# Recurrence of a linear-memory layer: far slope rows accumulated by TensorE from diagonal matrices

### What does this kernel compute?

```python
def _ln2(M):
    mu = jnp.mean(M, axis=(-2, -1), keepdims=True)
    var = jnp.mean((M - mu) ** 2, axis=(-2, -1), keepdims=True)
    return (M - mu) * jax.lax.rsqrt(var + EPS_LN)

def step(M, kv):
    k_t, v_t = kv
    v_pred = jnp.einsum('bf,bfd->bd', k_t, M)
    surprise = jnp.linalg.norm(v_t - v_pred, axis=-1, keepdims=True)
    delta = k_t[:, :, None] * v_t[:, None, :]
    M = M + eta_c[None, :, None] * surprise[:, :, None] * delta
    return (_ln2(M), None)
M, _ = jax.lax.scan(step, M0, (kT, vT))
```

### Which lines change?

Rows 8 to 15 of the slopes are no longer updated by VectorE in steps 0 to 6. VectorE multiplies the identity by `w` of steps 0 to 3, and later of 4 and 5, into 4x4 diagonal matrices. TensorE adds up in bank 7 the start value of those rows, the spread of `lin`, and the six products of a diagonal matrix with the table. ScalarE copies the 80 sums to `slope` in step 6, and VectorE adds the term of step 6 itself in step 7. At the border the spread of rows 0 to 7 moves behind the first clamp, that of rows 8 to 15 (columns from 9 on) behind the first quadratic term. ScalarE's scaling of the memory moves from steps 6 to 9 to steps 5, 7, 8 and 9.

```diff
-    EARLY = 4
+    NEAR, BY_PE, HANDED = 8, 6, (4, 6)
+    MEM_STEPS = (5, 7, 8, 9)
...
+            def far_rows(c):
+                pe.wait_ge(slope_parts, parts_of(c) + 3)
+                cells = (CH - NEAR) * (NU - NEAR - 1)
+                far = banks[7][0:B, 0:cells]
+                pe.matmul(far, ident[0:B, 0:B], far_slopes(c), start=True, stop=False)
+                if c >= 1:
+                    pe.matmul(far.rearrange("p (t u) -> p t u", t=CH - NEAR)[:, :, 0:CH - NEAR - 1], of_sequence[:, :],
+                              spread[:, NEAR:CH, NEAR + 1:CH], start=False, stop=False)
+                for u in range(BY_PE):
+                    if u == HANDED[0]:
+                        pe.wait_ge(slope_parts, parts_of(c) + 4)
+                    m = pe.matmul(far, w_diag[:, u, :], far_cells(c, u), start=False, stop=(u == BY_PE - 1))
+                m.then_inc(slope_out, 1)
...
-                    for part, (bank, steps) in enumerate(((banks[7], slice(0, EARLY)), (banks[5], slice(EARLY, CH)))):
-                        pe.wait_ge(spread_made, 2 * (c - 1) + part + 1)
-                        pe.matmul(bank[0:B, 0:(steps.stop - steps.start) * CH], of_sequence[:, :],
-                                  spread[:, steps, :].rearrange("p t u -> p (t u)"), start=True, stop=True).then_inc(lin_done, 1)
+                    pe.wait_ge(slope_parts, parts_of(c) + 1)
+                    pe.matmul(banks[7][0:B, 0:NEAR * CH], of_sequence[:, :], spread[:, 0:NEAR, :].rearrange("p t u -> p (t u)"),
+                              start=True, stop=True).then_inc(slope_out, 1)
...
                     pe.matmul(banks[3][0:F, 2 * B:3 * B], ones[0:B, :], rho_diag[:, :], start=True, stop=True).then_inc(rho_out, 1)
+                far_rows(c)
...
                 def turn_slopes(u):
-                    s = slope[:, half, u + 1:CH, 2 * u + 3:NR:2]
+                    end = NEAR if u <= BY_PE else CH
+                    s = slope[:, half, u + 1:end, 2 * u + 3:NR:2]
...
+                def hand_over(lo, hi):
+                    shape = [B, hi - lo, B]
+                    tt(w_diag[:, lo:hi, :], w[:, 0, lo:hi].unsqueeze(2).to_broadcast(shape),
+                       ident[0:B, 0:B].unsqueeze(1).to_broadcast(shape), ALU.mult).then_inc(slope_parts, 1)
+                def take_far_back():
+                    dve.wait_ge(slope_kept, 2 * c + 1)
+                    s = far_slopes(c)
+                    counted(stt(s, far_cells(c, BY_PE), w[:, 0, BY_PE:BY_PE + 1], s, ALU.mult, ALU.add))
+                    dve.wait_ge(scan_chain, done)
...
-                    spread_out(0, EARLY).then_inc(spread_made, 1)
-                    spread_out(EARLY, CH).then_inc(spread_made, 1)
...
                 clamp(0, p_0)
                 square_at = done
                 if c >= 1:
+                    dve.wait_ge(scan_chain, lin_at)
+                    spread_out(0, NEAR, 0)
...
                 add_square(0, done)
                 dve.wait_ge(slope_ready, c + 1)
                 if c >= 1:
-                    dve.wait_ge(lin_kept, 2 * c - 1)
+                    spread_out(NEAR, CH, NEAR + 1)
+                    dve.wait_ge(slope_kept, 2 * c)
                 for t in range(CH):
                     add_linear(t)
...
-                    if t == 0 and c >= 1:
-                        dve.wait_ge(lin_kept, 2 * c)
+                    if t == BY_PE + 1:
+                        take_far_back()
                     turn_slopes(t)
+                    if t == HANDED[0] - 1:
+                        hand_over(0, HANDED[0])
+                    if t == HANDED[1] - 1:
+                        hand_over(*HANDED)
...
+                    if t == BY_PE:
+                        act.wait_ge(slope_out, 2 * c + 1)
+                        act.activation(far_slopes(c), banks[7][0:B, 0:(CH - NEAR) * (NU - NEAR - 1)].rearrange(
+                            "p (t u) -> p t u", t=CH - NEAR), ACT.Copy).then_inc(slope_kept, 1)
-                    if t == 6 and c >= 1:
+                    if t == 4 and c >= 1:
                         act.wait_ge(rho_out, c)
...
-                    if 6 <= t < 6 + B and c >= 1:
-                        scale_memory(t - 6)
+                    if t in MEM_STEPS and c >= 1:
+                        scale_memory(MEM_STEPS.index(t))
```

More of the change, by code:

```diff
@@ L176, in seq_postln_kernel @@
             lin = sb("lin", [P, CH], scope=A)
+            w_diag = sb("w_diag", [B, BY_PE, B], scope=A)
             spread = sb("spread", [P, CH, CH], scope=A)
@@ L257, in seq_postln_kernel @@
             sem, "tabs_in tabs_made tabs_sent old_done old_kept prods_made squared base_done half_turn_done turned".split())
-        kv_prods_done, products_done, spread_made, lin_done, lin_kept, scan_chain, y_made, w_made, T_made, tau_made = map(
-            sem, "kv_prods_done products_done spread_made lin_done lin_kept scan_chain y_made w_made T_made tau_made".split())
+        kv_prods_done, products_done, slope_parts, slope_out, slope_kept, scan_chain, y_made, w_made, T_made, tau_made = map(
+            sem, "kv_prods_done products_done slope_parts slope_out slope_kept scan_chain y_made w_made T_made tau_made".split())
         partial_made, slope_ready, rescaled, rho_inverted, rho_made, rho_out, rho_kept, mem_scaled, wT_done, wT_kept = map(
@@ L332, in rows_landed, with parts_of, far_cells, far_slopes @@
             return (c // 2 + 1) * 3 * B * 16
+        def parts_of(c):
+            return 4 * c - 2
+        def far_cells(c, u):
+            j0, nt, nu = Z_TILES[u // GROUP]
+            first = Z_AT[u // GROUP] + (u - j0) * nt * nu
+            z = now[0:B, c % 2, first:first + nt * nu].rearrange("p (t u) -> p t u", t=nt)
+            return z[:, NEAR - j0:nt, NEAR - j0:nu]
+        def far_slopes(c):
+            return slope[:, c % 2, NEAR:CH, 2 * NEAR + 3:NR:2]
         def of(b):
@@ L794, in _ @@
                     pe.wait_ge(mem_scaled, c)
-                    pe.wait_ge(lin_kept, 2 * c)
                     for b in range(B):
@@ L807, in _ @@
                     m.then_inc(cross_done, 1)
-                    if c >= 1:
-                        pe.wait_ge(lin_kept, 2 * c)
                     for b in range(B):
@@ L1413, in turn_slopes @@
                 def turn_slopes(u):
-                    s = slope[:, half, u + 1:CH, 2 * u + 3:NR:2]
+                    end = NEAR if u <= BY_PE else CH
+                    s = slope[:, half, u + 1:end, 2 * u + 3:NR:2]
                     j0, nt, nu = Z_TILES[u // GROUP]
                     first = Z_AT[u // GROUP] + (u - j0) * nt * nu
-                    z = now[0:B, half, first:first + nt * nu].rearrange("p (t u) -> p t u", t=nt)[:, u + 1 - j0:nt, u - j0:nu]
+                    z = now[0:B, half, first:first + nt * nu].rearrange("p (t u) -> p t u", t=nt)[:, u + 1 - j0:end - j0, u - j0:nu]
                     counted(stt(s, z, w[:, 0, u:u + 1], s, ALU.mult, ALU.add))
+                def hand_over(lo, hi):
[7 more added lines that the diff above has]
+                    dve.wait_ge(scan_chain, done)
                 dve.wait_ge(tab_in[half], landed(c))
@@ L1426, in _, with spread_out @@
                     counted(stt(lin[:, :], lin_tab[:, half, CH:2 * CH], banks[1][:, CH:CH + 1], lin_part[:, :], ALU.mult, ALU.add))
[L1428 to L1431, removed]
+                def spread_out(lo, hi, first):
+                    shape = [P, hi - lo, CH - first]
+                    tt(spread[:, lo:hi, first:CH], lin[:, lo:hi].unsqueeze(2).to_broadcast(shape),
+                       lin_tab[:, half, 2 * CH + first:3 * CH].unsqueeze(1).to_broadcast(shape), ALU.mult).then_inc(slope_parts, 1)
                 p_0, minus_q = level[:, 0:1], level[:, 1:2 * CH:2]
                 if c >= 1:
-                    dve.wait_ge(scan_chain, done)
-                    spread_out(0, EARLY).then_inc(spread_made, 1)
-                    spread_out(EARLY, CH).then_inc(spread_made, 1)
+                    lin_at = done
                     p_0, minus_q = banks[2][0:B, 0:1], banks[2][0:B, CH:2 * CH]
@@ L1826, in _ @@
                     if t == 0 and c >= 1:
[L1827 to L1830, removed]
+                        act.wait_ge(slope_out, 2 * c)
+                        act.activation(slope[:, half, 0:NEAR, 1:2 * CH:2], banks[7][0:B, 0:NEAR * CH].rearrange("p (t u) -> p t u", u=CH),
+                                       ACT.Copy).then_inc(slope_kept, 1)
                     if t < CH - 1:
```

### Where does the old version spend its time?

How to read it: one execution, slowest core, us unless ns; L and a number is a source line. 1 busy time by engine, 2 the same in 40 slices (tenths; PEclk the granted TensorE clock), 3 DMA queues, 4 the chain that set the end, 5 groups by cost and what they waited for, 6 DMA issues and landing times.

```text
span 1511.3 us, 27962 instructions
## 1 busy us (share of the span) xinstructions
PE 1058.0 (70%) x8088; PEld 679.3 (45%) x8088; DVE 1050.3 (69%) x5190; ACT 824.3 (55%) x2598; POOL 357.9 (24%) x363
## 2 busy tenths in 40 slices
PE   7998998998989995044455455545554554389997
PEld 3665665665657774022222222222222222158995
DVE  3555555556544553899999999999999999954444
ACT  3655565655633442166666666666666666643652
POOL 3765675776740010000000000000000000004214
PEclk9999999999999996555555555555555555579999
DMA  4000000000000113150000000000000000001211
GB/s 176 1 2 1 1 2 1 1 2 1 2 7 1 38 39 76 40 186 9 7 9 8 8 7 9 8 8 8 8 8 7 9 8 9 3 1 55 86 54 52
DMA packets 54984, 36.19 MB, mean 24 GB/s; under 512 B 31392, under 2 KB 50728, under 8 KB 54064
## 3 DMA queue, kind: packets, MB, share of 16 engines
q1 hardware_dynamic: 52336, 30.94, 7.1%
q0 software_dynamic: 1536, 3.15, 0.7%
q10 hardware_dynamic: 960, 0.31, 0.2%
HBM read 18.91 MB, written 13.97 MB: 22 GB/s over the span
## 4 chain that ended last, share of the span: by engine, by line
DVE 44%; PE 11%; issue 4%; DMA 1%; ACT 1%; DVEq 0%; SPq 0%; ACTq 0%; POOLq 0%; POOL 0%
DVE level L1213 13%; DVE partial L1213 8%; DVE slope L1213 8%; DVE step_w L1213 5%; DVE y L1213 5%; PE bank L1001 2%; PE bank L961 2%; PE bank L1016 2%; PE bank L972 2%; DVE spread L1210 1%; PE bank L848 1%; DVE prods L1213 1%; DVE xw L1489 1%; DVE lin L1213 1%; DVE x_rows L1213 0%
## 5 line engine op out<-in xcount | busy, mean ns | idle before, releaser
L487 POOL TENSOR_SCALAR probs<-probs,row_stats 128x512 f32<-128x512 f32 (+3 forms) x256 | 273.8, 1085 | 146.4 <-DVE row_stats L1226 146.3
L1824 ACT ACTIVATE w<-level,y 4x2 f32<-4x2 f32 x512 | 151.2, 295 | 197.7 <-DVE y L1213 181.2
L1712 ACT ACTIVATE probs<-masked,row_stats 128x512 f32<-128x512 f32 (+3 forms) x256 | 141.5, 554 | 168.2 <-DVE row_stats L1119 167.4
L1837 ACT ACTIVATE tau<-w,partial,slope 4x1 f32<-4x1 f32 x480 | 185.1, 386 | 51.8 <-DVE partial L1213 10.0
L821 PE MATMUL bank<-kg_all,mem 64*128 64x32 f32 x248 | 59.3, 400 | 174.2 <-ACT mem L1813 174.2
L525 POOL TENSOR_TENSOR rho<-level,neg_half 4x1 f32<-4x1 f32 x1 | 0.5, 538 | 716.6 <-DVE level L1484 716.6
L1213 DVE SCALAR_TENSOR_TENSOR slope<-now,w,slope 4x270 f32<-4x270 f32 (+14 forms) x480 | 149.9, 312 | 0.5 <-issue 0.5
L1213 DVE SCALAR_TENSOR_TENSOR level<-slope,w,partial 4x36 f32<-4x36 f32 (+15 forms) x512 | 117.1, 229 | 28.5 <-ACT slope L1829 5.8
L821 PEld LDWEIGHTS bank<-kg_all,mem 64*128 64x128 f32 x248 | 55.1, 324 | 177.4 <-ACT mem L1813 177.4
L1213 DVE SCALAR_TENSOR_TENSOR partial<-now,step_w,level 4x36 f32<-4x36 f32 (+15 forms) x512 | 116.8, 228 | 17.0
L1119 DVE CUSTOM_DVE_ANT_0 masked<-bank,mask 128x512 f32<-128x512 f32 (+3 forms) x256 | 114.9, 486 | 8.2 <-PE bank L600 7.2
(11 more groups left out here) (312 smaller groups left out, 2186.5 us busy)
## 6 DMA issues: line engine op xcount, KB each, us to landing
scratch_gram<-gram SPq DMA_DIRECT2D x3, 768.0 KB, 4.0
weights<-in_W SPq DMA_DIRECT2D x2, 1024.0 KB, 12.6
gg_rows<-scratch_g SPq DMA_DIRECT2D x128, 4.0 KB, 1.6
gg_rows<-scratch_gm SPq DMA_DIRECT2D x128, 4.0 KB, 1.7
vv_rows<-scratch_vt SPq DMA_DIRECT2D x128, 8.0 KB, 1.7
weights<-in_we SPq DMA_DIRECT2D x1, 2048.0 KB, 8.7
spare<-in_we SPq DMA_DIRECT2D x1, 2048.0 KB, 13.2
scratch_y<-vT_all SPq DMA_DIRECT2D x8, 256.0 KB, 2.6
```

What stands on the lines that cost most here:

```text
L487: pool.tensor_scalar(probs[:, i % SLOTS, hh, 0:W], probs[:, i % SLOTS, hh, 0:W], row_stats[:, i % 8, hh, 2:3], None, ALU.mult).then_inc(pr ...
L1712: act.activation(probs[:, i % SLOTS, hh, 0:W], masked[:, i % 2, hh, 0:W], ACT.Exp, bias=row_stats[:, i % 8, hh, 0:1], scale=-1.0, accum_ou ...
L1824: act.activation(w[:, :, t:t + 1], level[:, 2 * t + 1:2 * t + 2].unsqueeze(1).to_broadcast([B, 2, 1]), ACT.Sqrt, bias=y[:, t:t + 1], scale ...
L1837: act.activation(tau[:, t + 1:t + 2], w[:, 0, t:t + 1], ACT.Sqrt, bias=partial[:, new:new + 1], scale=slope[:, half, t, new:new + 1]).then ...
```

### How fast was the old version?

| what | value |
|---|---|
| time, median of 3 runs | 1514.84 us (1513.79 to 1517.7) |
| profiled execution, its own time | 1513.1 us |
| its span | 1511.3 us |
| VectorE (DVE) busy in the span | 1050.3 us, 69% |
| ScalarE (ACT) busy | 824.3 us, 55% |
| TensorE (PE) busy | 1058.0 us, 70% |
| chain that ended last | DVE 44%, PE 11%, issue 4%, DMA 1%, ACT 1% |
| 650 to 1360 us, inside the recurrence | DVE busy 633.12 us of 710, ACT 442.76, PE 358.76 |
| granted TensorE clock in that stretch | 0.51 of full speed |

### Faster or slower?

The kernel now needs 1.4% less time.

The changed kernel takes 1493.87 us (1491.87 to 1496.35, 4 runs) against 1514.32 us before, measured beside it: ratio 0.9862, 95% interval 0.984 to 0.9885, so 20 us less. Timed a second time it took 1497.25 us against 1513.05: ratio 0.9895, 0.9878 to 0.9911, 16 us less. The two traces stand 17 us apart: spans of 1511.3 and 1494.3 us.

A forecast was written before the change was run, and what follows sets the result against it. It took VectorE's issue in the third stage's recurrence as the bound: 32 times 0.28 us from the steps and 31 times 0.1 us from the border, some 12 us less, giving 1503 us, range 1494 to 1515.

The forecast's parts named there:

- That VectorE sets the steps: Third-stage recurrence: VectorE's issue is the cost; cutting 840 elements a chunk at 1.04 ns saves 0.87 us.
- What the hand-over costs: Steps, on VectorE: two added products making the diagonal matrices, 0.13 us each, 0.26 us a chunk.
- The take-back: Step 7, VectorE takes the far rows back: 80-element update about 0.29 us plus 0.04 us wait, 0.33 us.
- The border of two chunks: Between chunks: spreads delay the first level 0.4 us; only 0.1 counts, as the linear term waits for ScalarE's slope copy.
- strongest way to the other side: TensorE's gather, 456 columns, 1.8 us; if 0.7 us late for step 7, chunks lose about 0.3 us, 1525 us; slower 0.14.

### Why was the prediction right in its direction and short in its size?

The main cause: VectorE issues the recurrence almost without a gap, so what leaves its queue leaves the time. With the slope updates of steps 0 to 6 cut alone and nothing put in their place, the kernel took 1488.5 us, 23 less. With the change its recurrence is 17.1 us shorter in the trace (668.7 to 651.6), of 16 to 20 measured. About 10 come from the slope updates of steps 0 to 6, and nearly 7 from the border of two chunks. The prediction was 12 us, 1503 in all: 9 and 3.

- That VectorE sets the steps: right. With those seven updates cut alone the steps lost 0.82 us a chunk of the 0.87 that 840 elements at 1.04 ns make. The missing 0.05 is ScalarE's: in step 7 its root came late behind a scaling of the memory. The change itself moves that scaling out of step 6.
- What the hand-over costs: mis-sized. It was put at 0.13 us for each of the two products, the distance at which the next operation starts behind a SCALAR_TENSOR_TENSOR on one column. Behind these plain products the next one starts 0.08 us later. The take-back was right: updates of 80 and 88 elements take 0.54 us where the one of 88 took 0.22, so 0.32. That would make 0.39 us a chunk; 0.33 was measured, where 0.28 was forecast. The 0.06 between went in step 5, where ScalarE's root starts 0.29 us behind its clamp and not 0.24; the change had put another copy of ScalarE's ahead of it, but that this is the reason is not shown. So the steps came out near the forecast partly by luck, a term too dear against one left out.
- The border of two chunks: this step of the prediction failed. It said that the first linear term already waited 0.19 us for ScalarE's copy of the slopes, so that of the 0.4 us for which the spreads held the first level back only 0.1 would count. The copy was not the wait. In the kernel before, ScalarE began to copy at 1065.00 us, the first copy, the one needed, takes 0.2 us on average, the quadratic term began only at 1065.39 and the linear one at 1065.82. In the changed kernel with the spreads put back ahead of the clamp the copy was over at 1057.99, before the quadratic term began at 1058.11, and the linear term still idled 0.19 us. In the kernel before with the waits ahead of the linear term cut from five to two, the idle time went, though the time did not (ratio 0.9996), since two of those waits, moved ahead of the quadratic term, cost 0.10 us there. So VectorE's own queue set the border before the change. With the change the first level comes 0.48 us earlier (0.41 us behind `lin_part` for 0.89); the larger spread takes back 0.20, and the linear term stands 0.06 later behind the quadratic one: 0.22 us are left, as measured, where 0.1 was forecast. With the spreads back ahead 0.15 of them go. In one point the prediction may have been right: ScalarE's copy does come later in the change and ends 0.04 us before the linear term starts, so the 0.06 may be its doing.
- The prediction's strongest way to the other side, TensorE's gather of the far rows coming late, was real but did not happen. The sum for it was wrong: 456 columns leave out the last two products. The eight matmuls have 616 columns and took 2.40 us (1060.37 to 1062.77), not 1.8; they fit even so. The gather ends while ScalarE is still at the root before the copy. With all six diagonal matrices handed over in step 5 it did come late: VectorE waited 1.27 us in step 7, and the kernel took 1534.33 us, 1.5% more than before the change. The early hand-over of four is what makes the change a gain, and it costs 0.08 us a chunk.

What stays open: why leaving out one of five waits changed nothing while going down to two took the idle time away, and whether the first linear term of the changed kernel waits for ScalarE's copy.

### What carries over to other kernels?

Where one engine issues a serial chain without gaps, count its issue slots, start to start, and hand away whatever is not needed until some steps later; the other engine's lateness matters only at the step that reads the result, so hand over early what is ready early. A releaser named for a short idle time is a guess when an instruction has several waits: look whether the operation named was still running when the wait ended. Here the copy that was needed had been over for 0.6 us, and trusting the name cost the prediction half of the border's gain.

### What did the runs show of the hardware?

An instruction with many waits can start later though all but the last of them have long been met: with four or five waits VectorE's linear term started 0.44 or 0.45 us behind the operation it depends on, with two 0.28; and the quadratic term came 0.10 us later with three waits than with one. Whether the number of waits or their kind makes the price is not shown. The Trainium skill, "VectorE: DVE Perf Modes", section "Rules for kernel authors", advises for chains of operations to keep the operations few and not to mind the semaphores. By these traces each small operation does take its 0.08 to 0.13 us, but the second half does not hold for an instruction of a tight chain that has three waits or more.

What a small VectorE operation costs in such a chain depends on its kind: the 4x16 product (TENSOR_TENSOR) lasts 155 ns and the next instruction starts 0.08 us behind it; a SCALAR_TENSOR_TENSOR on one column lasts 200 ns and the next one starts 0.13 us behind it.
